# Copies of the kept state, and the first decay's argument, on GpSimd instead of ScalarE

## What was changed

GpSimd takes over the two copies of the kept state of each tile (at steps p = 1 and p = 5, behind the product with C of that step) and a new small product of A with the first token's delta (p = 4, behind `u`). ScalarE keeps the exponential of that product, now at p = 6 instead of p = 3; GpSimd's carry goes from p = 6 to p = 7.

```diff
@@ -35,7 +35,7 @@
     "crep0", "crep2", "crep4", "crep6", "crep7", "crep5", "ht0", "ht1", "ht2", "ht3",
     "yt_mm", "bc_mm", "du_mm", "dpre_mm", "b_mm", "y_mm", "d_mm", "mean_mm",
     "mrow_mm", "ffn_mm",
-    "a_exp", "d1_add", "d0", "a0", "carry", "zero_col", "bc_ev", "du_ev", "sp_exp", "sp_ln", "dae", "st_ev",
+    "a_exp", "d1_add", "a0", "carry", "zero_col", "bc_ev", "du_ev", "sp_exp", "sp_ln", "dae", "st_ev",
     "r_ev", "clo_mm", "mlo_mm", "mhi_ev", "mean_ev", "mrow_ev", "chi_ev", "cw_ev", "e_ev", "srr", "see",
     "arow", "fe", "sq", "lnq", "rq", "sq_l", "arow_l",
     "nmr", "o_ev_l",
@@ -44,6 +44,7 @@
     "part_mm", "part_ev", "st_mm",
     "et_l", "out_p", "s_ev", "e_ev_v", "o_ev_p",
     "cmul_v", "srr_v", "ser",
+    "ad",
 ) + tuple("wr%d" % kt for kt in range(16))
 
 
@@ -289,7 +290,7 @@
             s.tok = sb("tok", [128, 46, NTB], F32)
             s.zero_b = sb("zero_b", [128, 2 * NTB], BF16)
 
-            s.d0_f = sb("d0_f", [128, 1], F32)
+            s.ad_f = sb("ad_f", [128, NST], F32)
             s.a0_f = sb("a0_f", [128, NST], F32)
             s.carry = sb("carry", [128, 3, NST], BF16)
             s.x_b = sb("x_b", [128, 24, TL], BF16)
@@ -629,9 +630,15 @@
                 s.gpsimd_cmul(e, k - 1)
             if k in (2, 4, 20):
                 s.diag_c(e, 0, {2: 1, 4: 2, 20: 3}[k])
+            if p == 1 and 1 <= j <= NJ - NDT:
+                s.gpsimd_state(e, j - 1, 1)
+            if p == 5 and j < NJ - NDT:
+                s.gpsimd_state(e, j, 0)
             if p == 4 and j + 2 < NJ:
                 s.tile_u(e, j + 2)
-            if p == 6 and NDT <= j + 2 < NJ:
+            if p == 4 and NDT <= j + 2 < NJ:
+                s.gpsimd_first(e, j + 2)
+            if p == 7 and NDT <= j + 2 < NJ:
                 s.gpsimd_carry(e, j + 2)
             for g in range(NKT):
                 for q, at in enumerate(CAST_AT):
@@ -691,6 +698,30 @@
             e.wait_ge(S["ut%d" % (j % 2)], j // 2 * 16)
         e.tensor_tensor(s.u_b[:, j % 2, :], s.delta[:, j % 3, :],
                         s.x_slot(j), ALU.mult).then_inc(S["u"], 1)
+
+    def gpsimd_state(s, e, j, half):
+        S = s.sem
+        e.wait_ge(S["scan"], j * NP + 4 * half + 4)
+        if j >= NDT:
+            e.wait_ge(S["carry"], j - NDT + 1)
+        q = 4 * half
+        e.tensor_copy(
+            s.state[:, j % NDT, 2 * q:2 * q + 8],
+            s.h[:, q:q + 4, :, TL - 1:TL].rearrange("p q n t -> p (q n t)")
+        ).then_inc(S["st_ev"], 1)
+
+    def gpsimd_first(s, e, j):
+
+        S = s.sem
+        n = j - NDT
+        e.wait_ge(S["sp_ln"], j + 1)
+        e.wait_ge(S["a_neg"], 1)
+        if n > 0:
+            e.wait_ge(S["a0"], n)
+        e.tensor_tensor(
+            s.ad_f[:], s.c_A[:, j % NDT * NST:(j % NDT + 1) * NST],
+            s.delta[:, j % 3, 0:1].broadcast_to([128, NST]), ALU.mult
+        ).then_inc(S["ad"], 1)
 
     def gpsimd_carry(s, e, j):
 
@@ -1184,12 +1215,8 @@
                 s.scalar_sp_exp(e, j + 2, s.ps_m)
             if p == 2 and j + 2 < NJ:
                 s.scalar_sp_ln(e, j + 2)
-            if p == 3 and NDT <= j + 2 < NJ:
+            if p == 6 and NDT <= j + 2 < NJ:
                 s.scalar_first(e, j + 2)
-            if p == 1 and 1 <= j <= NJ - NDT:
-                s.scalar_state(e, j - 1, 1)
-            if p == 5 and j < NJ - NDT:
-                s.scalar_state(e, j, 0)
             if j >= 1 and p == (LAG - 1 if y_soon(j - 1) else LAG):
                 s.scalar_r(e, j - 1)
             if st == S_BC + 4 and c + 1 < NCH:
@@ -1277,6 +1304,8 @@
         if j >= 3:
             e.wait_ge(S["u"], j - 2)
             e.wait_ge(S["dae"], (j - 2) * NP)
+        if j >= NDT + 3:
+            e.wait_ge(S["ad"], j - NDT - 2)
         dt = j % NDT
         e.activation(s.delta[:, j % 3, :], src, AF.Exp, bias=s.c_dtb[:, dt:dt + 1]
                      ).then_inc(S["sp_exp"], 1)
@@ -1305,26 +1334,10 @@
 
         S = s.sem
         n = j - NDT
-        a_tile = s.c_A[:, j % NDT * NST:(j % NDT + 1) * NST]
-        e.wait_ge(S["sp_ln"], j + 1)
-        if n > 0:
-            e.wait_ge(S["a0"], n)
-        e.activation(s.d0_f[:], s.delta[:, j % 3, 0:1], AF.Copy
-                     ).then_inc(S["d0"], 1)
-        e.wait_ge(S["d0"], n + 1)
+        e.wait_ge(S["ad"], n + 1)
         if n > 0:
             e.wait_ge(S["carry"], n)
-        e.activation(s.a0_f[:], a_tile, AF.Exp, scale=s.d0_f[:, 0:1]
-                     ).then_inc(S["a0"], 1)
-
-    def scalar_state(s, e, j, half):
-        S = s.sem
-        e.wait_ge(S["scan"], j * NP + 4 * half + 4)
-        q = 4 * half
-        e.activation(
-            s.state[:, j % NDT, 2 * q:2 * q + 8],
-            s.h[:, q:q + 4, :, TL - 1:TL].rearrange("p q n t -> p (q n t)"),
-            AF.Copy).then_inc(S["st_ev"], 1)
+        e.activation(s.a0_f[:], s.ad_f[:], AF.Exp).then_inc(S["a0"], 1)
 
     def scalar_r(s, e, j):
         S = s.sem
```

## The computation

```python
x_dbl = einsum('bld,kd->blk', x, x_proj_w)      # 128 delta ranks, 16 B, 16 C
delta = softplus(einsum('blr,dr->bld', x_dbl[..., :128], dt_proj_w) + dt_proj_b)
A = -exp(A_log)                                  # 2048 x 16
dae = exp(delta * A);  dbx = delta * B * x       # per token, channel, state
state = dae * state + dbx                        # 2048 tokens in order
y = sum_n(state * C) + x * D
x = layernorm(x + y)
out = (x @ weight) * scale, its rows rescaled by tanh of their norm and a cap
x = layernorm(x + out)
```

## Baseline

| what | value |
|---|---|
| time, median of 3 runs | 1212.08 us (1211.13 to 1212.68) |
| the profiled execution: time | 1210.78 us |
| its span (slowest core) | 1209.2 us; cores 1205.6 to 1209.2 |
| VectorE busy | 1154.5 us, 95% |
| ScalarE busy | 977.6 us, 81% |
| GpSimd busy | 944.1 us, 78% |
| TensorE busy | 920.1 us, 76% |
| granted TensorE clock, by core | 0.914 to 0.920 |

### Its profile

The page is one execution under the profiler, slowest core; times in us unless marked ns, Lnnn a source line. Parts: engine busy times, 40 slices in busy tenths (PEclk is TensorE's granted clock), DMA queues, the critical chain, the costliest instruction groups (busy, mean ns, idle before and its releaser), DMA issues.

```text
span 1209.2 us, 28580 instructions; the slowest of 8 cores (1205.6 to 1209.2 us)
## 1 busy us (share of the span) xinstructions
PE 920.1 (76%) x8919; PEld 595.6 (49%) x9076; DVE 1154.5 (95%) x606; ACT 977.6 (81%) x1719; POOL 944.1 (78%) x686
## 2 busy tenths in 40 slices
PE   4466566756689998767679998767669999688992
PEld 1344444544455555445455555544445555455551
DVE  1999999999999999999999999999999999999966
ACT  1677777777787799999878899998878789999945
POOL 2999788786997677689998777678999667679940
PEclk9588988899899998888899999888899999899996
DMA  8599989977786696545587698545596767458986
GB/s 116 94 138 127 161 132 115 142 122 122 142 147 141 146 168 107 90 101 136 110 175 175 138 162 143 76 107 105 117 177 166 154 128 141 77 127 219 196 181 176
DMA packets 370722, 166.25 MB, mean 137 GB/s; under 512 B 336896, under 2 KB 354656, under 8 KB 369040
## 3 DMA queue, kind: packets, MB, share of 16 engines
q1 hardware_dynamic: 349936, 132.47, 58.5%
q0 software_dynamic: 20640, 31.96, 16.1%
HBM read 83.55 MB, written 25.23 MB: 90 GB/s over the span
## 4 chain that ended last, share of the span: by engine, by line
DVE 27%; issue 21%; ACT 20%; PE 15%; POOL 8%; DMA 6%; SPq 3%; ACTq 1%; DVEq 0%; POOLq 0%
DVE h L1698 27%; ACT dae_x L1300 10%; ACT dae_x L1298 5%; PE pa L970 4%; PE pb L1050 3%; POOL r_b L819 3%; DMA hT<-h 3%; POOL g L718 2%; DMA c_dtw<-dtw 2%; PE pb L949 2%; PE pb L932 1%; SPq L573 1%; POOL r_b L833 1%; PE pa L1150 1%; PE pb L890 1%
## 5 line engine op out<-in xcount | busy, mean ns | idle before, releaser
L1698 DVE TENSOR_TENSOR_SCAN h<-dae_x,pa 128x1024 bf16<-128x1024 f32 x512 | 1116.6, 2262 | 8.7 <-ACT dae_x L1300 4.2
L718 POOL TENSOR_TENSOR g<-h,C_rep 128x1024 bf16<-128x1024 bf16 x294 | 623.4, 2127 | 171.6 <-DVE h L1698 163.2
L970 PE MATMUL pa<-diagB,uT 128*128 128x128 bf16 x4096 | 364.0, 231 | 233.6 <-DVE h L1698 226.8
L1298 ACT ACTIVATE dae_x<-delta,c_A 128x512 f32<-128x512 bf16 x512 | 367.0, 717 | 154.9 <-DVE h L1698 153.5
L970 PEld LDWEIGHTS pa<-diagB,uT 128*128 128x128 bf16 x4096 | 269.0, 102 | 398.4 <-issue 383.8
L1300 ACT ACTIVATE dae_x<-delta,c_A 128x511 f32<-128x511 bf16 x512 | 361.7, 706 | 0.0
L1050 PE MATMUL pb<-r_b,w_sl 128*128 128x512 bf16 x747 | 192.6, 379 | 1.1
L949 PE MATMUL pb<-diagC,hT 128*128 128x128 bf16 x1728 | 148.4, 236 | 4.9 <-DMA hT<-h 4.9
L949 PEld LDWEIGHTS pb<-diagC,hT 128*128 128x128 bf16 x1728 | 123.8, 107 | 26.4 <-issue 15.6
L932 PE MATMUL pb<-g,eye_b 128*128 128x512 bf16 x296 | 122.7, 414 | 7.6 <-issue 3.1
L1050 PEld LDWEIGHTS pb<-r_b,w_sl 128*128 128x128 bf16 x768 | 71.6, 98 | 70.6
(11 more groups left out here) (195 smaller groups left out, 738.7 us busy)
## 6 DMA issues: line engine op xcount, KB each, us to landing
w_sl<-wbf SPq DMA_DIRECT2D x64, 512.0 KB, 4.4
out<-r_b POOLq DMA_DIRECT2D x12, 1024.0 KB, 5.3
wbf<-wsw POOLq DMA_DIRECT2D x64, 128.0 KB, 5.5
x_b<-xT POOLq DMA_DIRECT2D x15, 512.0 KB, 7.7
C_rep<-bcscr SPq DMA_DIRECT2D x20, 256.0 KB, 4.1
hT<-h SPq DMA_TRANSPOSE x216, 3.7
out<-diagB SPq DMA_DIRECT2D x4, 512.0 KB, 5.2
w_sl<-wbf SPq DMA_DIRECT2D x3, 384.0 KB, 3.7
```

The source lines that it names most:

```text
L718: e.tensor_tensor(s.g[:, g % NG, :, :], s.h[:, p, :, :], s.c_rep(p), ALU.mult).then_inc(S["cmul"], 1)
L970: mm = e.matmul(s.ps_b[:, k % 2, n, tb * 128:(tb + 1) * 128], s.uT[:, j % 2, tb, :], s.diagB[:, p, tb, n, :], start=True, stop=True, skip_ ...
L1298: e.activation(s.dae_x[:, k % 3, 0, :], s.delta[:, j % 3, :], AF.Exp, scale=s.c_A[:, n:n + 1])
L1698: e.tensor_tensor_scan(s.h[:, p, :, :].rearrange("p n t -> p (n t)"), s.dae_x[:, k % 3, :, :].rearrange("p n t -> p (n t)"), s.ps_b[:, k % ...
```

## Measured

The edit cost 2.8% of the run time.

The kernel after the change takes 1245.43 us (median of five runs, 1244.73 to 1259.47) against 1212.08 us: a ratio of 1.0275, 95% interval 1.0263 to 1.0288, or 33.35 us more. The profiled execution took 1245.43 us, with a span of 1243.9 us on its slowest core.

What follows compares the result with a forecast made beforehand. The prediction took VectorE's gapless scans as the bound, waiting for copies queued on GpSimd: 1212 + 6.5 + 9 + 9 + 1 - 1 = 1236.5 us. It predicted 1236 us, range 1224 to 1246.

Steps and rivals of the forecast that it cites:

- VectorE bounds the kernel: Where the change acts, 512 scans on VectorE start every 2.19 us and last 2.26 us, with no gaps left.
- ScalarE's relief: Sparing ScalarE 96 copies of 0.20 us and a few more small ones gives back at most 1 us.
- a copy may be three steps late: A scan into place 0 or 4 needs the copy made at most three steps earlier.
- a product with C about seven: GpSimd's product with C may trail the scans by about seven steps.
- the largest delay of a stretch counts once: At a boundary, delays of scans 256, 260 and 264 aren't added up; the largest counts, and VectorE never wins it back.
- 6.5 us for the first chunk boundary: First chunk boundary, no layernorm passes ahead of it: about 6.5 us late by the same queue of operations.
- 9 and 9: Second and third chunk boundaries: scans wait for copies queued on GpSimd, 9 us lost at each.
- 1 for ties inside: Inside chunks 1 and 2: one or two ties behind GpSimd's 4 us passes give 1 us.
- The term for the added instructions: Second boundary: some eight added GpSimd instructions since the pass at 577.16 make scan 264 another 1.6 us late.
- the prediction's other term of 7.4 us: Second boundary: the copy for scan 264 stands behind the product begun at 620.04, done at 622.4 at the earliest: 7.4 us late.

## Afterwards

### Why the direction and the mechanism were right, and the start of the kernel was missed

**The main cause.** The change costs 33.35 us (1212.08 to 1245.43) because GpSimd makes the 96 copies of the kept state in its own order, behind work of 1 to 4 us apiece, and the scans, which fill VectorE without a gap, wait for them: 34.9 us in seventeen waits of the slowest core (33.1 to 33.9 on the others), each ending 0.31 us behind a copy. With the copies alone moved, the kernel took 1244.1 us. With the same copies one step earlier in GpSimd's order it took 1220.7. A copy lasts 0.19 us either way. So its place in the queue costs the time, and not its work or the handover between the engines.

**That VectorE bounds the kernel and ScalarE's relief buys almost nothing.** This held. ScalarE was spared 19.5 us of busy time (977.6 to 958.1), and VectorE's waits for everything but copies fell by 1.1 us in the median of the eight cores (6.1 to 5.0). The prediction had allowed it 1. On the two profiled slowest cores they fell from 8.7 to 4.1.

**That a copy may be three steps late, a product with C about seven, and that the largest delay of a stretch counts once.** This held. Scans into places 0 and 4 waited, the two that need copies of the tile before, and none waited for a product with C. The forecast of 6.5 us for the first chunk boundary came out at 6.9. For chunks 1 and 2 with the boundaries behind them 19 us were forecast (9 and 9, and 1 for ties inside) and 20.5 measured: 9.8 and 10.7. The split was off: inside the two chunks 2.8 and 4.2 us rather than a half each, at the boundaries 7.0 and 6.6 rather than 9.

The term for the added instructions was too small. The prediction gave the second boundary 1.6 us for eight of them, counted from a long layernorm pass on. Five stand between that pass and the copy for scan 264. But GpSimd was running late well before: from its product with C of 513.19 us (of the trace before) to the one of 620.04, behind which that copy stands, it idles as long as before (3.5 us against 3.6), so that it caught nothing up, and 17 added instructions lie in between. The first of the two products stands 11.29 us later in the kernel after the change, the second 13.80 later:

```profile
633.84 2.12 POOL L749 TENSOR_TENSOR g<-h,C_rep 128x1024 bf16<-128x1024 bf16 x1
```

That is 2.5 us where the sum had 1.6. With the prediction's other term of 7.4 us for the work already in the queue it makes 9.9, and chunk and boundary together took 9.8. That is also why a wait inside the chunk comes off the next boundary: both are the same lateness of GpSimd, and the second scan to wait pays only what the first has not.

**The step that failed: the sum had no term for the start of the kernel.** It went through the three boundaries and the insides of chunks 1 and 2, and took GpSimd to keep up elsewhere. At the ninth scan GpSimd is further behind than anywhere else (the copy begins 15.7 us after the end of the last scan that it reads; at the boundaries it is at most 14.9), since it has just made six diagonal forms of B and then has three of C, the DMA issues for the weights and `u` between its first products. Its timeline in the kernel after the change:

```profile
47.70 2.14 POOL L749 TENSOR_TENSOR g<-h,C_rep 128x1024 bf16<-128x1024 bf16 x1
49.77 0.59 POOL L673 DMA_DIRECT2D wbf<-wsw  x1
50.37 1.91 POOL L771 TENSOR_TENSOR diagC<-eye_b,bcT 128x1024 bf16<-128x1024 bf16 x1
52.23 2.12 POOL L749 TENSOR_TENSOR g<-h,C_rep 128x1024 bf16<-128x1024 bf16 x1
54.29 0.56 POOL L673 DMA_DIRECT2D wbf<-wsw  x1
54.86 1.91 POOL L771 TENSOR_TENSOR diagC<-eye_b,bcT 128x1024 bf16<-128x1024 bf16 x1
56.73 1.15 POOL L699 TENSOR_TENSOR u_b<-delta,x_b 128x512 bf16<-128x512 bf16 x1
57.82 0.56 POOL L673 DMA_DIRECT2D wbf<-wsw  x1
58.39 2.13 POOL L749 TENSOR_TENSOR g<-h,C_rep 128x1024 bf16<-128x1024 bf16 x1
60.45 0.19 POOL L708 COPY state<-h 128x8 bf16<-128x8 bf16 x1
```

The copy ends at 60.64 us. VectorE had finished its first eight scans at 53.5 and stood 7.46 us, a fifth of the whole loss. The same queue, without the copy, stood in the trace before:

```profile
58.70 4.21 POOL L718 TENSOR_TENSOR g<-h,C_rep 128x1024 bf16<-128x1024 bf16 x2
```

The first of these two products is the one that the copy had to stand behind. It ended about 60.8 us, and the ninth scan began at 53.75: a lateness of 7 us could be read there as at the boundaries. Making only that first tile's two copies on ScalarE gave back 3.6 us and not 7.5, because the first copy of the next tile then held up the seventeenth scan for 3.65 us.

**What the prediction did not see at all: a second loss under the first.** With all copies on ScalarE, and only the small product, the exponential and the carry changed, the kernel took 1224.45 us, 12 us more than before. The product stands behind `u` on GpSimd, and ScalarE, which also goes in order, waited 23.5 us for it in six places, up to 6.3 us. At the three chunk boundaries that made scans late by 9.9 us. In the changed kernel the scans at these boundaries are held up by copies already, so the two losses overlap and don't add up: with the copies moved and the product left on ScalarE the kernel took 1244.1 us (1.0279 of the time before), with both moved 1245.4 (1.0275). The sum of the prediction was therefore not harmed by leaving it out, but an engineer who had put back only the copies would have been left with 12 us.

**The sum.** In medians over the eight cores the scans wait 33.8 us for copies, all other waits of the scans shrink by 1.1 us, the first scan starts 0.8 us later (35.7 to 36.5), and from the start of the last scan to the end it takes 0.4 us more (54.0 to 54.4): 33.9 us, and the median span grew by 34.0 (1208.2 to 1242.2). The forecast of 1236 us was 9 us short, of which the start of the kernel makes 7.5. The measured 1245.43 lies just under the upper end of the stated range, 1246: the width of the range took in the missing term, not the sum.

**Whether GpSimd's work also slows the scan beside it.** It doesn't: a scan lasts 2262 ns on average before and after, and 2261 with the copies one step earlier. On the slowest core after the change the 227 scans beside which GpSimd worked nearly all the time lasted 2262 ns, and the five beside which it did nothing 2262 as well. By the Trainium skill, "SBUF — State Buffer", section "Who interferes with whom", a VectorE instruction with at most one input in SBUF, outside the two-port modes, doesn't contend with GpSimd. The trace agrees: the scan reads one input from SBUF and the other from PSUM, and its time didn't move.

### What to carry to other kernels

Moving a small instruction to an engine with lower occupancy is priced by what stands ahead of it in that engine's order, at its worst place, and not by its own 0.2 us or by the mean share: find the last moment at which its reader can still do without it, and hold the engine's trace against that along the whole kernel, the start included. If it has to move, put it ahead of the long work whose deadline is later. And after undoing the visible wait look for a second one beneath it. The waits of one bound engine can overlap: here the two parts cost 32 and 12 us alone and 33 together, so that undoing the smaller one first would have shown nothing.

### What the runs showed of the hardware

From the end of a GpSimd copy to the start of the scan that waited for it the traces show 0.31 us, in all seventeen places; that steadiness found the five waits that the profile had put down to ScalarE or TensorE.

A copy of 8 elements a partition takes GpSimd 0.19 us by its row, where ScalarE took 0.20. From its start to the start of the next instruction it is 0.15 us (601.68 to 601.83), so the rows overlap a little. The Trainium skill, "Perfetto Trace Analysis", section "GPSIMD Engine Instruction", advises timing GpSimd by the spacing of starts and not by the reported span; for these copies the two differ by 0.04 us.
